# Eight-head attention with folded output weights: reassociating the product after the softmax

## What was changed

The output weight is applied to the tokens first (`tokens_out`, two heads at once), and the result is weighed by probabilities that have already been normalised (`weigh3`). Sums of the exponentials come from ScalarE (`accum_out`), reciprocals from VectorE, and GpSimd scales `p3` in place before it is turned. All heads accumulate in one PSUM bank, which starts with the turned tokens; the result stands turned (channels by tokens), is copied by ScalarE to `yt` and turned back for the layer norm. GpSimd also splits `mo` instead of `xs`.

```diff
 @block.gpsimd
-            pool.wait_ge(norm_done[2], NCH)
-            flat = xs[:, 1, :, :].rearrange("p c f -> p (c f)")
-            st.link(pool.tensor_tensor(xs_hi[:, :, :].rearrange("p c f -> p (c f)"), flat, zeros[:, :], ALU.add))
-            pool.tensor_tensor(xs_lo[:, :, :].rearrange("p c f -> p (c f)"), flat,
-                               xs_hi[:, :, :].rearrange("p c f -> p (c f)").bitcast(F32), ALU.subtract).then_inc(xs_split, 1)
+            pool.wait_ge(comb_done, 1)
+            pool.wait_ge(m_copied, 3)
+            for n in range(0, HEADS, 2):
+                st.link(pool.tensor_tensor(mo_hi[:, n:n + 2, :], mo[:, n:n + 2, 0:C], zeros[:, :].rearrange("p (h c) -> p h c", h=2), ALU.add))
+                pool.tensor_tensor(mo_lo[:, n:n + 2, :], mo[:, n:n + 2, 0:C], mo_hi[:, n:n + 2, :].bitcast(F32), ALU.subtract).then_inc(mo_split, 1)
...
+            for h in range(HEADS):
+                pool.wait_ge(rr3_done, h + 1)
+                for c in range(NCH):
+                    i = pool.tensor_scalar(p3[:, h % 2, c, :], p3[:, h % 2, c, :], rr3[:, h, c:c + 1], 0.0, ALU.mult, ALU.add)
+                i.then_inc(pn3_done, 1)
 @block.tensor
             def turn3(h):
-                pe.wait_ge(exp3_done, NCH * (h + 1))
+                pe.wait_ge(pn3_done, h + 1)
...
+            def tokens_out(u):
+                pe.wait_ge(mo_split, u + 1)
...
+                for k in range(NCH):
+                    outp = PS[:, U3_BANK[u % 2], T * k:T * k + T]
...
+                    pe.matmul(outp, x_hi[:, 1, at], w_hi, start=(k == 0), stop=False)
+                    pe.matmul(outp, x_hi[:, 1, at], w_lo, start=False, stop=False)
+                    i = pe.matmul(outp, x_lo[:, 1, at], w_hi, start=False, stop=(k == NCH - 1))
+                i.then_inc(u3_ready, 1)
+            def weigh3(h):
+                u, s = divmod(h, 2)
+                pe.wait_ge(u3hi_done, u + 1)
                 pe.wait_ge(pthi_done, h + 1)
...
+                outp = PS[:, ACC_BANK, 0:T]
+                for k in range(NCH):
+                    pe.matmul(outp, u_hi[:, u % 2, k, s, :], pt_hi[:, h % 2, k, :], start=False, stop=False)
+                pe.wait_ge(u3lo_done, u + 1)
+                for k in range(NCH):
+                    pe.matmul(outp, u_lo[:, u % 2, k, s, :], pt_hi[:, h % 2, k, :], start=False, stop=False)
                 pe.wait_ge(ptlo_done, h + 1)
...
+                    i = pe.matmul(outp, u_hi[:, u % 2, k, s, :], pt_lo[:, h % 2, k, :], start=False,
+                                  stop=(h == HEADS - 1 and k == NCH - 1))
+                i.then_inc(pu3_ready, 1)
-            def out3(h):
...
+            tokens_out(0)
             q3(2)
-            for i in range(1, HEADS + 3):
+            for i in range(1, HEADS + 2):
                 if i <= HEADS:
                     turn3(i - 1)
                 if i + 1 < HEADS:
                     s3(i + 1)
...
+                if i % 2 == 0 and i // 2 < UNITS:
+                    tokens_out(i // 2)
+                if i >= 2:
+                    weigh3(i - 2)
                 if i == 3:
                     q3(3)
...
+            for c in range(NCH):
+                pe.wait_ge(yt_done, c + 1)
+                pe.transpose(PS[:, YT_BANK[c], 0:P], yt[:, P * c:P * c + P], ident).then_inc(yt_ready, 1)
 @block.scalar
                     act.activation(p3[:, h % 2, c, :], s3_place(h, c), ACT.Exp, scale=-1.0,
-                                   bias=mn3[:, h, c:c + 1]).then_inc(exp3_done, 1)
+                                   bias=mn3[:, h, c:c + 1], accum_out=sum3[:, h, c:c + 1]).then_inc(exp3_done, 1)
...
             exps3(0)
-            for i in range(1, HEADS + 2):
+            high_tokens_out(0)
+            for i in range(1, HEADS + 1):
                 if i < HEADS:
                     exps3(i)
-                if i <= HEADS:
-                    high_probs(i - 1)
-                if i >= 2:
-                    copy_context(i - 2)
+                high_probs(i - 1)
+                if i % 2 == 0 and i // 2 < UNITS:
+                    high_tokens_out(i // 2)
...
+            act.wait_ge(pu3_ready, HEADS)
+            for c in range(NCH):
+                act.copy(yt[:, P * c:P * c + P], PS[:, ACC_BANK, P * c:P * c + P]).then_inc(yt_done, 1)
 @block.vector
+            def inverse_sums(h):
+                dve.wait_ge(exp3_done, NCH * (h + 1))
+                dve.reciprocal(rr3[:, h, :], sum3[:, h, :]).then_inc(rr3_done, 1)
...
             least(0)
             least(1)
             rest_queries(1)
-            for i in range(1, HEADS + 3):
+            inverse_sums(0)
+            rest_tokens_out(0)
+            for i in range(1, HEADS + 1):
                 if i + 1 < HEADS:
                     least(i + 1)
-                if HEADS - 1 <= i <= HEADS:
-                    rest_probs(i - 1)
-                if i >= 3:
-                    add_head(i - 3)
-                if i < HEADS - 1:
-                    rest_probs(i - 1)
+                if i < HEADS:
+                    inverse_sums(i)
+                rest_probs(i - 1)
+                if i % 2 == 0 and i // 2 < UNITS:
+                    rest_tokens_out(i // 2)
                 if i % 2 == 1 and (i + 3) // 2 < UNITS:
                     rest_queries((i + 3) // 2)
```

More of the change, by code:

```diff
@@ L169, in build @@
         q_hi, q_lo = sb("q_hi", [P, 2, 2, T], F32R), sb("q_lo", [P, 2, 2, T], F32R)
-        xs_hi, xs_lo = sb("xs_hi", [P, NCH, C], F32R), sb("xs_lo", [P, NCH, C], F32R)
+        mo_hi, mo_lo = sb("mo_hi", [P, HEADS, C], F32R), sb("mo_lo", [P, HEADS, C], F32R)
+        u_hi, u_lo = sb("u_hi", [P, 2, NCH, 2, C], F32R), sb("u_lo", [P, 2, NCH, 2, C], F32R)
+        sum3 = sb("sum3", [P, HEADS, NCH])
         mn3 = sb("mn3", [P, HEADS, NCH])
@@ L173, in build @@
         pt_hi, pt_lo = sb("pt_hi", [P, 2, NCH, T], F32R), sb("pt_lo", [P, 2, NCH, T], F32R)
-        ctx3 = sb("ctx3", [P, 2, T])
         rr3 = sb("rr3", [P, HEADS, NCH])
+        yt = sb("yt", [P, T])
         xf = sb("xf", [P, NCH, C])
@@ L226, in build @@
         wf_ready, wf_done = sems("wf_ready wf_done")
[L227 to L230, removed]
+        mo_split, q3_ready, q3hi_done, q3lo_done, s3_ready, min3_done, exp3_done, pt3_ready = sems(
+            "mo_split q3_ready q3hi_done q3lo_done s3_ready min3_done exp3_done pt3_ready")
+        pthi_done, ptlo_done, rr3_done, pn3_done, u3_ready, u3hi_done, u3lo_done, pu3_ready = sems(
+            "pthi_done ptlo_done rr3_done pn3_done u3_ready u3hi_done u3lo_done pu3_ready")
+        yt_done, yt_ready = sems("yt_done yt_ready")
         xsum_ready, xsum_done, res_ready, res_done, f1_ready, f1_done, f_ready, o_done, stored = sems(
@@ L250, in q3_bank @@
         def q3_bank(u):
-            return CTX3_BANK[0] if u == 1 else Q3_BANK
+            return U3_BANK[1] if u == 1 else Q3_BANK
         def q3_place(u, s):
-            return PS[:, OUT3_BANK if (u, s) == (0, 1) else q3_bank(u), T * s:T * s + T]
+            return PS[:, U3_BANK[0] if (u, s) == (0, 1) else q3_bank(u), T * s:T * s + T]
         def s3_place(h, c):
@@ L266, in u1_pairs @@
             return (0, 1) if n == 0 else (n + 1,)
-        def out3_place(h):
-            return PS[:, Q3_BANK if h >= 2 and h % 2 == 0 else OUT3_BANK, 0:NCH * (C + 1)]
         def split_count(h):
@@ L300, in build @@
         ROUTE_BANK, H_BANK, EO_BANK, WF_BANK = 7, (3, 4, 2, 1), (5, 6, 0), 4
-        S3_BANK, PT3_BANK, CTX3_BANK, Q3_BANK, OUT3_BANK = (0, 1), (2, 3), (4, 5), 6, 7
-        XSUM_BANK, F1_BANK, F_BANK, RES_BANK = (0, 7), (1, 2, 3, 4), 5, 6
+        S3_BANK, PT3_BANK, U3_BANK, Q3_BANK, ACC_BANK = (0, 1), (2, 3), (5, 4), 6, 7
+        YT_BANK, XSUM_BANK, F1_BANK, F_BANK, RES_BANK = (0, 3), (6, 5), (1, 2, 3, 4), 0, ACC_BANK
         @block.sync
@@ L631, in _ @@
             pe.matmul(PS[:, ROUTE_BANK, 0:NCH * E], ones[0:1, :], row[:, R_BR:R_BR + NCH * E], start=True, stop=False)
+            keep_clock(1, EO_BANK[1])
             transpose_tokens(1, xe)
-            keep_clock(1, EO_BANK[1])
+            keep_clock(2, EO_BANK[1])
             def hidden_start(e):
@@ L733, in turn3 @@
                 i.then_inc(pt3_ready, 1)
-            def context3(h):
-                pe.wait_ge(pthi_done, h + 1)
[L737 to L743, removed]
+            def tokens_out(u):
+                pe.wait_ge(mo_split, u + 1)
+                if u == 0:
+                    pe.wait_ge(q3lo_done, 2)
+                elif u == 1:
+                    pe.wait_ge(q3lo_done, 3)
+                else:
+                    pe.wait_ge(u3lo_done, u - 1)
+                for k in range(NCH):
+                    outp = PS[:, U3_BANK[u % 2], T * k:T * k + T]
+                    at = slice(P * k, P * k + P)
+                    w_hi = mo_hi[:, 2 * u:2 * u + 2, :].rearrange("p h c -> p (h c)")
+                    w_lo = mo_lo[:, 2 * u:2 * u + 2, :].rearrange("p h c -> p (h c)")
+                    pe.matmul(outp, x_hi[:, 1, at], w_hi, start=(k == 0), stop=False)
```

(75 more changed lines are left out.)

## What the kernel has to compute

```python
def _L3_attn_ref(x, Wq, bq, Wk, bk, Wv, bv, Wo, bo):
    ...
    q = (x @ Wq.T + bq).reshape(b, s, h, hd)
    k = (x @ Wk.T + bk).reshape(b, s, h, hd)
    v = (x @ Wv.T + bv).reshape(b, s, h, hd)
    scores = jnp.einsum('bqhd,bkhd->bhqk', q, k) / jnp.sqrt(jnp.float32(hd))
    attn = jax.nn.softmax(scores, axis=-1)
    ctx = jnp.einsum('bhqk,bkhd->bqhd', attn, v).reshape(b, s, h * hd)
    return ctx @ Wo.T + bo
```

## The kernel as it stood

| | before |
|---|---|
| time, median of 2 runs | 94.18 us (93.95 to 94.41) |
| profiled execution: time | 94.45 us |
| profiled execution: span of the slowest core | 92.5 us |
| PE busy | 84.8 us (92%) |
| VectorE (DVE) busy | 59.2 us (64%) |
| ScalarE (ACT) busy | 47.1 us (51%) |
| GpSimd (POOL) busy | 23.9 us (26%) |
| share of PE in the chain that ended last | 77% |
| L755, matmuls of `out3`, x32 | 5.1 us, 281 ns each |
| L1259, token additions, x16 | 4.9 us, 347 ns each |
| L955, `pt_hi`, x8 | 4.8 us, 602 ns each |
| L962, context copy, x8 | 3.0 us, 373 ns each |

### Its profile

One profiled execution on the slowest core, in us unless ns is written; L12 is line 12 of the kernel. 1 busy time (PEld: TensorE's weight loads), 2 busy tenths in 40 slices (PEclk: granted clock), 3 DMA queues, 4 the chain that ended last, 5 costly groups with the idle time before them and its releaser, 6 DMA issues.

```text
span 92.5 us, 1882 instructions; the slowest of 8 cores (90.6 to 92.5 us)
## 1 busy us (share of the span) xinstructions
PE 84.8 (92%) x669; PEld 75.5 (82%) x669; DVE 59.2 (64%) x205; ACT 47.1 (51%) x113; POOL 23.9 (26%) x48
## 2 busy tenths in 40 slices
PE   5989896999997998979999999989999999999970
PEld 5877594887765985859999998779999999999870
DVE  4545452698755758785832436947698888689830
ACT  4130345257442458065824568426887766841540
POOL 5060099999991074000000000071000000000000
PEclk9999999999999999998589999999999999999999
DMA  1989999994000000000000000000000000000001
GB/s 33 233 211 307 331 290 310 347 317 179 0 0 0 4 11 0 0 0 0 0 7 0 0 0 0 0 0 7 0 0 0 0 4 0 7 0 0 0 0 57
DMA packets 2058, 6.14 MB, mean 66 GB/s; under 512 B 241, under 2 KB 1026, under 8 KB 1794
## 3 DMA queue, kind: packets, MB, share of 16 engines
q1 hardware_dynamic: 2048, 6.03, 21.7%
q10 hardware_dynamic: 2, 0.00, 0.0%
HBM read 5.90 MB, written 0.13 MB: 65 GB/s over the span
## 4 chain that ended last, share of the span: by engine, by line
PE 77%; DVE 12%; ACT 4%; issue 3%; POOL 0%; DVEq 0%; ACTq 0%; POOLq 0%
PE PS L659 8%; PE PS L391 7%; PE PS L743 4%; PE PS L732 4%; PE PS L755 4%; PE PS L443 3%; PE PS L643 3%; PE PS L648 3%; PE PS L479 3%; PE PS L492 3%; PE PS L644 3%; PE PS L746 2%; PE PS L457 2%; PE PS L718 2%; PE PS L719 2%
## 5 line engine op out<-in xcount | busy, mean ns | idle before, releaser
L391 PE MATMUL PS<-zeros 128*128 128x128 f32 x94 | 14.6, 302 | 1.1 <-POOL zeros L333 1.1
L391 PEld LDWEIGHTS PS<-zeros 128*128 128x128 f32 x94 | 13.4, 216 | 2.1 <-POOL zeros L333 1.1
L1217 DVE SCALAR_TENSOR_TENSOR tok<-PS,comb,tok 128x128 f32<-128x128 f32 x16 | 4.9, 347 | 6.6 <-PE PS L659 6.5
L922 ACT ACTIVATE hT<-PS,in_b 128x256 f32<-128x256 f32 x16 | 6.5, 469 | 4.2 <-PE PS L659 4.2
L659 PE MATMUL PS<-w,hT 128*128 128x128 f32 x64 | 8.4, 277 | 0.0
L659 PEld LDWEIGHTS PS<-w,hT 128*128 128x128 f32 x64 | 7.9, 194 | 0.4 <-issue 0.3
L948 ACT ACTIVATE p<-PS,mn 128x256 f32<-128x256 f32 x16 | 6.7, 473 | 1.1 <-DVE mn L1238 0.6
L374 POOL TENSOR_TENSOR w_hi<-w,zeros 128x256 fp32r<-128x256 f32 x8 | 5.9, 740 | 4.7 <-DVE xs L1126 4.7
L378 POOL TENSOR_TENSOR xs_hi<-xs,zeros 128x256 fp32r<-128x256 f32 x1 | 0.7, 727 | 24.7 <-DVE xs L1126 24.7
L355 POOL TENSOR_TENSOR wfold<-wraw 128x1143 f32<-128x1143 f32 x3 | 6.3, 2085 | 0.0
L375 POOL TENSOR_TENSOR w_lo<-w,w_hi 128x256 fp32r<-128x256 f32 x8 | 5.9, 735 | 0.6
(11 more groups left out here) (245 smaller groups left out, 211.0 us busy)
## 6 DMA issues: line engine op xcount, KB each, us to landing
w<-dram_w SPq DMA_DIRECT2D x2, 1024.0 KB, 14.0
wraw<-dram_wv SPq DMA_DIRECT2D x1, 576.0 KB, 6.2
woT<-dram_wo SPq DMA_DIRECT2D x1, 576.0 KB, 8.1
wraw<-dram_wq SPq DMA_DIRECT2D x1, 576.0 KB, 9.3
wraw<-dram_wk SPq DMA_DIRECT2D x1, 576.0 KB, 10.6
wf1raw<-dram_wf SPq DMA_DIRECT2D x1, 256.0 KB, 14.7
wf<-dram_wf SPq DMA_DIRECT2D x1, 256.0 KB, 14.8
in_b<-dram_b SPq DMA_DIRECT2D x1, 251.5 KB, 3.3
```

What stands on the lines that cost most here:

```text
L391: pe.matmul(PS[:, bank, 0:P], zeros[:, 0:P], zeros[:, 0:P], start=True, stop=True)
L922: act.activation(hT[:, e % 2, hc, :], PS[:, H_BANK[e % len(H_BANK)], T * hc:T * hc + T], ACT.Gelu, bias=bcol(B_B1 + HC * e + hc)).then_inc ...
```

## A guess before measuring

A closed ring of 3.2 us a head, not TensorE's 2.15, was taken to bound the loop: head 7 +7.4 us, tail -0.9, net +6.5, a little added for the clock; 100.9 us, range 98.6 to 103.8.

## Measured

New time over old: 1.075, so slower.

| | before | after |
|---|---|---|
| time, median | 94.16 us (10 runs) | 101.26 us (11 runs) |
| ratio to before | 1 | 1.075, 95% interval 1.070 to 1.080 |
| profiled execution: time | 94.45 us | 101.87 us |
| profiled execution: span of the slowest core | 92.5 us | 100.1 us |
| first transposes of the head loop to the last | 15.05 us | 23.01 us |

The account below looks back on a forecast made before the run.

Parts of the forecast that it names:

- a ring through three engines: Head loop, TensorE, VectorE and GpSimd: each head's transposes wait in a closed circle, 3.2 us a head against 2.15.
- The clock: TensorE in the head loop: idling may lower its granted clock and lengthen the 1.36 us; a little added for it.
- What sets the pace: Head loop: no longer TensorE, but transposes and scores 1.36, minimum 0.69, reciprocal 0.16, scalings 0.82, four handovers; 3.2 us.
- head 7, which has no minimum ahead of it: Last head of the loop: needs some 1.5 us after six turns of 3.2 us, its transposes at 87.5.
- The scaling: GpSimd, each head: two scalings of 128x256 at 0.41 us, 0.82 us together.
- the handovers: Between engines, each head: four of about 0.05 us.
- The first transposes: Ahead of head 0: about 1.8 us later, at 66.85, for second minimum, query remainder 0.68, reciprocal and scaling.
- Heads 0 to 7: Head loop, first transposes to last: from 66.85 to 87.5 us, where before they ran from 65.07 to 80.12.
- The start of the attention: Stretch ahead of the head loop: the prediction has no term for a change there.
- The tail: Last transposes to layer-norm statistics: about 3.4 us instead of 4.38, taken as -0.9 us.
- The other side: Head loop: scaling and reciprocal hide under TensorE's work, saving 8 x 0.1 and some 1.2 us; 92.2 us; faster 0.03.

## Looking back

### Why the prediction was right

The prediction was 100.9 us in a range of 98.6 to 103.8; measured were 101.26 us. The main cause of the measured outcome is the one it named: the change closes a ring through three engines that takes 3.24 us a head, where TensorE's own work took 2.15. Two reorderings, each of one engine and with all work kept, show it: with the scores computed ahead of the transposes on TensorE alone the kernel took 94.88 us, and with the reciprocal ahead of the next minimum on VectorE alone 96.02, against 101.26 with both orders as changed and 94.16 before. With zeros multiplied in TensorE's waits, which holds its clock, the kernel still took 100.50 us.

The clock can be taken out of the comparison. These are the spans of the cores whose granted clock was 1.000 over the whole span, in the executions behind the ratios:

| kernel | such cores | median span | range |
|---|---|---|---|
| before | 72 | 90.9 us | 90.4 to 91.9 |
| after | 5 | 98.1 us | 97.9 to 98.5 |
| after, with zeros in TensorE's waits | 28 | 98.1 us | 97.5 to 98.7 |
| after, reciprocal ahead of the minimum | 15 | 93.8 us | 93.5 to 94.3 |
| after, scores ahead of the transposes | 38 | 92.6 us | 92.1 to 93.1 |
| after, transposes not waiting for the scaling | 29 | 90.0 us | 89.5 to 90.5 |

At full clock the change costs 7.2 us, the order on TensorE alone gives back 5.5, that on VectorE alone 4.3. The rest of the 6.4 and 5.2 us that came back in the time is low clock in the loop, which went away together with the waits.

The Trainium skill, PSUM — Partial Sum Buffer, in Engine vs sequencer instructions, says that the queues of ScalarE, VectorE and GpSimd are strict FIFO and that matmuls start and complete in program order. This case agrees: the reciprocal of 0.16 us, whose exponentials were done (0.2 us of waiting for them in all), stood behind a minimum that waited 9.3 us for scores.

Point by point:

- **What sets the pace.** Forecast: a ring of transposes and scores (1.36 us), minimum (0.69), reciprocal (0.16), two scalings (0.82) and handovers, 3.2 us. Measured: 3.23 to 3.25 us in every turn at full clock, and about 1.7 us for head 7, which has no minimum ahead of it (forecast 1.5). The scaling was mis-sized: it takes 0.94 us for two, not 0.82. The minimum holds the chain for only 0.61 us and the handovers take 0.15 us instead of 0.20, which takes that back, so the sum came closer than its terms. With two more scalings a head the interval became 4.16 us, so this term does enter one for one.
- **The first transposes.** Forecast: 1.8 us later, since minimum, query remainder, reciprocal and scaling now stand ahead of them. Measured: 1.81 us later, counted from the first query matmul. The four steps named add up to 2.35 us by the forecast's own figures, and what was taken off for work that they replace was not said, so the exact hit proves less than it seems to.
- **Heads 0 to 7.** Forecast: 20.65 us instead of 15.05. Measured: 23.01 us on the slowest core and, with matmuls on zeros in TensorE's waits and the clock at 1.000, 21.05 us on the slowest core of that kernel (66.08 to 87.13). So 6.0 of the 7.96 us are the ring and the other 2.0 on that core are the clock, which the prediction had named and given only 0.2 us.
- **The clock.** It fell where TensorE had been waiting: between 64 and 68 us TensorE was busy for 2.02 of 4 us, and the next stretch was at half clock, 1.2 of 2.4 GHz. The view of windows of after, slowest core (busy us of PE, PEld, DVE, ACT and POOL, then the clock):

```profile
64.00:68.00 4.00, 2.02 (x16) 1.61 (x14) 2.17 (x6) 2.72 (x9) 0.95 (x3) 0.98 0.00 0
68.00:72.00 4.00, 3.02 (x14) 3.02 (x15) 1.67 (x3) 1.48 (x5) 0.92 (x2) 0.50 0.00 0
...
80.00:84.00 4.00, 2.33 (x18) 2.02 (x18) 2.12 (x5) 2.58 (x10) 1.48 (x4) 1.00 0.00 0
```

  The two intervals it touched took 4.95 and 3.44 us. The last row warns against a simple rule: TensorE was nearly as idle there, and the clock stayed full. Holding the clock with zeros in the whole loop brought the time to 100.50 us, so it is worth 0.8 us of 7.1 there; in the profiled execution of the changed kernel (101.87 us, longer than the median) the slowest core lost 2.0 us by it.
- **The start of the attention.** The prediction put a change there at nothing; it came 1.15 us sooner on the slowest core. This is not work saved. Before, the slowest core had a granted clock of 0.65 from 44 to 48 us, and after the change no core fell there. The two cores that had had the full clock before began at 59.67 and 59.70 us, and after at 60.18 and 60.01, a little later. What took that stretch of low clock away is open: the matmuls on zeros ahead of the loop put back as they were did not bring it back. The gain here (1.15 us) and the loss in the loop beyond the forecast (2.36 us, of which 0.2 were allowed for) were two errors that cancelled in part, so the time came closer than the terms: that share of the hit is luck.
- **The tail.** Forecast: 0.9 us less from the last transposes to the statistics, as one copy and a transpose replace the out-projection and token additions of the last heads. Measured: 1.08 us less. The forecast's sum does not close: its terms add up to 3.2 us, it wrote 3.4 and took 0.9 off, and for the other side it put the same gain at 1.2. Measured was a tail of 3.30 us.
- **The other side.** Had the reciprocal and the scaling hidden under TensorE's work, 92.2 us were forecast. With exactly this link taken away (the scaled probabilities go unread, so the result lacks the division), and the same work on every engine, the kernel took 92.24 us. The lighter TensorE work is real: heads 0 to 7 in 14.31 us instead of 15.05, and a tail of 3.08 us instead of 4.38. That the number agrees to 0.04 us is luck, though. At full clock the gain is 90.9 to 90.0 us, 0.9 and not 2.0, as the attention begins 0.5 us later and the first transposes another 0.6 us; the other microsecond goes with the low clock that, before the change, at least one core had in every execution (in the profiled one from 44 to 48 us). The wait for the normalised probabilities takes away all of the gain and 7.1 us more.

### What to carry to other kernels

When a new step is put between two stages of a software-pipelined loop, follow the wait through the program order of every engine it touches, not only through the data: an instruction placed behind another one inherits what that one waits for. Add up a whole turn of such a circle and count how many iterations it serves; if the sum per iteration is above the busiest engine's work, the loop runs at the circle's pace whatever was saved. An order can then cure it with no instruction made faster: here one exchanged pair of calls on TensorE gave back 6.4 of 7.1 us, as one turn then served two heads. When such a fix is judged, compare cores at the same granted clock as well: of these 6.4 us, 5.5 are the order and the rest is the clock that came back with it.

### What was not expected of the hardware

- The scaling of 128x256 on GpSimd, with a factor for each partition taken from a tile, took 479 ns on the average, where the scaling by a constant of the same size took 408. The two differ also in the type written (f32 in place against fp32r to another tile), and no run tells which of these costs the 71 ns. In the kernel before, GpSimd's scalings by constants took 298 ns for 128x128, 408 for 128x256 and 625 for 128x512, about 0.85 ns for each element of a partition more. The Trainium skill, GPSIMD Engine Reference, in 3.1 Elementwise — side-by-side cycle accounting, says that for k ≤ 2 "the body is RD/WR-port-bound at 1.03 cyc/elem", which by that page's 1.2 GHz is an estimate of 0.86 ns. The rows of these scalings, which have one input and two operations for each element (taken here as k = 2), agree.
- A sum of exponentials taken along by ScalarE is not free: each exponential is followed by a read of the accumulator of 204 ns, 3.3 us for sixteen; the exponentials themselves stayed at 473 ns. It was off the chain in the changed kernel, but with the reciprocal ahead of the minimum the exponentials with these reads stood in it, 1.02 us for two.
